# A three-layer graph GRU: another order of VectorE, ScalarE and GpSimd work in steps 1 to 3

### What does this kernel compute?

```python
def reference(x, adj, weight, w_ih, w_hh, b_ih, b_hh):       # x, adj: 64 x 128 x 128
    A = (adj != 0).astype(x.dtype)
    h = jnp.maximum(_layernorm(x, axis=-1), 0.0)
    for i in range(3):
        m = jnp.einsum('bnd,de->bne', h, weight[i])
        aggr = jnp.einsum('bst,bsd->btd', A, m)
        gi, gh = aggr @ w_ih.T + b_ih, h @ w_hh.T + b_hh
        i_r, i_z, i_n = jnp.split(gi, 3, axis=-1)
        h_r, h_z, h_n = jnp.split(gh, 3, axis=-1)
        r, z = sigmoid(i_r + h_r), sigmoid(i_z + h_z)
        n = jnp.tanh(i_n + r * h_n)
        h = (1.0 - z) * n + z * h
    return x + h
```

### What does the change do?

In slots 1 to 3 (`opening`) the order of the queues is another. VectorE: the difference of the last step ahead of the row statistics; `shift` and `square_rows` behind the reset product; mask and statistics of the next group behind the candidate's input. In slot 1 alone, the new state of step 0 ahead of the low part of the aggregate, and the low part of the third layer's weight behind that. ScalarE: the first half of the normalising behind the high part of the aggregate, the second behind the candidate; in slot 1 the state copy and the weight's high part behind the high part of the aggregate. GpSimd: the inverse deviation behind the low part of the state. No instruction is added or taken away.

```diff
--- before.py
+++ after.py
@@ -436,13 +436,18 @@
                 for st in first_steps(s, it, TAKE):
                     if not third:
                         transferred_lo(st)
-                for st in first_steps(s, it, STATISTICS):
-                    inverse_deviation(st)
+                opening = 1 <= s <= 3
+                if not opening:
+                    for st in first_steps(s, it, STATISTICS):
+                        inverse_deviation(st)
                 for st in leaving(s, it):
                     residual(st)
                 for st in gates(s - 1, it):
                     if st.l < L - 1:
                         state_lo(st)
+                if opening:
+                    for st in first_steps(s, it, STATISTICS):
+                        inverse_deviation(st)
 
             run_slots(pool, slot)
 
@@ -577,8 +582,6 @@
                         final_update_gate(st)
                     else:
                         update_gate(st)
-                if s == 1:
-                    v_part_hi(2)
                 if s > 1:
                     for when in ("own", "early"):
                         for st in prepared(s, it, "transpose", when):
@@ -590,26 +593,37 @@
                     centre(EARLY[1])
                     first_state(EARLY[0])
                     act.wait_ge(bias_ready, 1)
-                for st in first_steps(s, it, NORMALISE):
-                    normalise(st, 0)
+                opening = 1 <= s <= 3
+                if not opening:
+                    for st in first_steps(s, it, NORMALISE):
+                        normalise(st, 0)
                 for st in first_steps(s, it, TAKE):
                     transferred_hi(st)
                 for st in gates(s, it):
                     reset_gate(st)
                 if s == 0:
                     v_part_hi(1)
-                if s <= 1:
+                if s == 0:
                     for st in prepared(s, it, "transpose", "early"):
                         take_transposed(st)
                         first_state(st)
+                if s == 1:
+                    take_transposed(EARLY[2])
                 for st in prepared(s, it, "aggregate", "late"):
                     aggregate_hi(st)
+                if s == 1:
+                    first_state(EARLY[2])
+                    v_part_hi(2)
+                if opening:
+                    for st in first_steps(s, it, NORMALISE):
+                        normalise(st, 0)
                 if s == 0:
                     centre(EARLY[2])
                 for st in prepared(s, it, "transpose", "late"):
                     take_transposed(st)
-                for st in first_steps(s, it, NORMALISE):
-                    normalise(st, 1)
+                if not opening:
+                    for st in first_steps(s, it, NORMALISE):
+                        normalise(st, 1)
                 for st in gates(s - 1, it):
                     if st.l < L - 1:
                         state_hi(st)
@@ -791,12 +808,23 @@
                         if st.l == 0:
                             first_state_lo(st)
 
+                def statistics_and_mask():
+                    for st in first_steps(s, it, STATISTICS):
+                        mask(st)
+                        aggregate_statistics(st)
+
+                def shift_and_squares():
+                    for st in first_steps(s, it, NORMALISE):
+                        shift(st)
+                    for st in first_steps(s, it, SQUARES):
+                        square_rows(st)
+
+
+                opening = 1 <= s <= 3
                 first_states_lo("own")
                 if s == 0:
                     aggregate_statistics(EARLY[1])
                     negate_mean(EARLY[1])
-                if s == 1:
-                    v_part_lo(2)
                 for st in prepared(s, it, "aggregate", "own"):
                     aggregate_lo(st)
                 if s == 0:
@@ -805,19 +833,19 @@
                     dve.tensor_tensor(b_rz[:, :], bi[:, 0:2], bh[:, 0:2], ALU.add).then_inc(bias_ready, 1)
                     scale(EARLY[1])
                     row_statistics(EARLY[2])
-                for st in first_steps(s, it, STATISTICS):
-                    row_statistics(st)
-                    mask(st)
-                    aggregate_statistics(st)
-                for st in first_steps(s, it, NORMALISE):
-                    shift(st)
-                for st in first_steps(s, it, SQUARES):
-                    square_rows(st)
+                if not opening:
+                    for st in first_steps(s, it, STATISTICS):
+                        row_statistics(st)
+                    statistics_and_mask()
+                    shift_and_squares()
                 for st in leaving(s, it):
                     square_state(st)
                 for st in gates(s - 1, it):
                     if st.n != FINAL.n:
                         difference(st)
+                if opening:
+                    for st in first_steps(s, it, STATISTICS):
+                        row_statistics(st)
                 for st in gates(s, it):
                     reset_product(st)
                 if s == FINAL.n:
@@ -827,16 +855,24 @@
                     aggregate_statistics(EARLY[2])
                     negate_mean(EARLY[2])
                     v_part_lo(1)
+                if opening:
+                    shift_and_squares()
+                if s == 1:
+                    new_state(EARLY[0])
                 for st in prepared(s, it, "aggregate", "late"):
                     aggregate_lo(st)
                 for st in gates(s - 1, it):
-                    if st.n != FINAL.n:
+                    if st.n not in (0, FINAL.n):
                         new_state(st)
+                if s == 1:
+                    v_part_lo(2)
                 for st in gates(s, it):
                     if st.n == FINAL.n:
                         final_candidate_input(st)
                     else:
                         candidate_input(st)
+                if opening:
+                    statistics_and_mask()
                 if s == 0:
                     scale(EARLY[2])
                 first_states_lo("late")
```

### What does the profiler show before the change?

The page is one execution under the profiler, slowest core; times in us unless marked ns, Lnnn a source line. Parts: engine busy times, 40 slices in busy tenths (PEclk is TensorE's granted clock), DMA queues, the critical chain, the costliest instruction groups (busy, mean ns, idle before and its releaser), DMA issues.

```text
span 285.1 us, 5138 instructions
## 1 busy us (share of the span) xinstructions
PE 272.2 (95%) x1437; PEld 227.0 (80%) x1437; DVE 211.3 (74%) x463; ACT 192.6 (68%) x345; POOL 154.5 (54%) x130
## 2 busy tenths in 40 slices
PE   7895998999999999999999999999999999999991
PEld 7683686888888888888888888888888888888880
DVE  3968876695977877886987877788667775665575
ACT  3673885867668686867678686866877747656632
POOL 2533547365274858466464857465745756543530
PEclk9999999999999999999999999999999999999996
DMA  8392051405025163534527163533416064220023
GB/s 214 90 219 79 1 127 57 113 0 140 10 68 121 42 107 110 94 90 96 124 64 156 40 108 113 88 97 84 66 51 98 37 110 80 32 37 2 2 39 109
DMA packets 104740, 23.65 MB, mean 83 GB/s; under 512 B 83984, under 2 KB 103056, under 8 KB 104720
## 3 DMA queue, kind: packets, MB, share of 16 engines
q1 hardware_dynamic: 103920, 23.02, 37.3%
q10 hardware_dynamic: 800, 0.39, 0.5%
HBM read 15.80 MB, written 7.60 MB: 82 GB/s over the span
## 4 chain that ended last, share of the span: by engine, by line
PE 81%; DVE 7%; DMA 3%; issue 3%; ACT 3%; POOL 1%; SPq 1%; DVEq 0%; ACTq 0%; POOLq 0%
PE ps_g L903 14%; PE ps_r L910 7%; PE ps_r L912 7%; PE ps_r L911 7%; PE ps_z L912 7%; PE ps_z L910 7%; PE ps_z L911 7%; PE ps_t L855 5%; PE ps_hn L910 4%; PE ps_in L910 3%; PE ps_hn L912 3%; PE ps_in L911 3%; PE ps_in L912 3%; PE ps_hn L911 3%; DMA x_all<-in_x_dram 1%
## 5 line engine op out<-in xcount | busy, mean ns | idle before, releaser
L393 POOL TENSOR_TENSOR zd<-z,zd 128x512 f32<-128x512 f32 x47 | 60.1, 1279 | 48.4 <-DVE zd L719 48.1
L706 DVE SCALAR_TENSOR_TENSOR rh<-ps_hn,bh,r 128x512 f32<-128x512 f32 x48 | 36.0, 751 | 47.9 <-ACT r L529 43.4
L399 POOL TENSOR_TENSOR h_lo<-h,h_hi 128x512 fp32r<-128x512 f32 x30 | 38.9, 1297 | 44.5 <-ACT h_hi L569 44.5
L554 ACT ACTIVATE ps_n<-rh,bi 128x512 f32<-128x512 f32 x47 | 32.5, 692 | 16.0 <-DVE rh L712 16.0
L569 ACT CAST h_hi<-h 128x512 fp32r<-128x512 f32 x30 | 18.6, 622 | 34.2 <-DVE h L725 34.1
L529 ACT ACTIVATE r<-ps_r,b_rz 128x512 f32<-128x512 f32 x48 | 32.9, 686 | 10.1 <-PE ps_r L912 9.9
L719 DVE TENSOR_TENSOR zd<-h,ps_n 128x512 f32<-128x512 f32 x46 | 31.5, 684 | 10.2 <-ACT ps_n L554 7.7
L903 PEld LDWEIGHTS ps_g<-mask_all,nat 128*128 128x128 f32 x256 | 33.0, 191 | 5.3 <-ACT nat L505 3.1
L903 PE MATMUL ps_g<-mask_all,nat 128*128 128x128 f32 (+1 forms) x256 | 34.2, 276 | 1.0 <-ACT nat L505 1.0
L697 DVE TENSOR_TENSOR g_lo<-ps_g,g_hi 128x512 fp32r<-128x512 f32 x48 | 33.0, 689 | 1.9 <-ACT g_hi L523 1.7
L523 ACT CAST g_hi<-ps_g 128x512 fp32r<-128x512 f32 x48 | 28.1, 585 | 8.2 <-PE ps_g L903 8.2
(11 more groups left out here) (117 smaller groups left out, 631.4 us busy)
## 6 DMA issues: line engine op xcount, KB each, us to landing
x_all<-in_x_dram SPq DMA_DIRECT2D x16, 256.0 KB, 3.0
adj_raw<-in_adj_dram SPq DMA_DIRECT2D x16, 256.0 KB, 3.3
x_squares<-in_x_dram SPq DMA_DIRECT2D x52, 64.0 KB, 2.3
bounce<-relu_squares SPq DMA_DIRECT2D x13, 256.0 KB, 2.0
h<-bounce SPq DMA_DIRECT2D x52, 64.0 KB, 2.6
out_dram<-x_squares SPq DMA_DIRECT2D x52, 64.0 KB, 2.0
out_dram<-out_rows SPq DMA_DIRECT2D x2, 256.0 KB, 2.5
out_dram<-relu_nat SPq DMA_DIRECT2D x1, 256.0 KB, 2.6
```

The lines of the kernel that those rows point to most:

```text
L393: pool.tensor_tensor(zd[st.ring][:, :], z_sb[st.ring][:, :], zd[st.ring][:, :], ALU.mult) \
L399: pool.tensor_tensor(h_lo[st.l + 1][st.parity][:, :], state(st.l + 1, st)[:, :], h_hi[st.l + 1][st.parity][:, :].bitcast(f32), ALU.subtract) \
L554: act.activation(ps_n[st.n % 2][:, :], rh[st.ring][:, :], ACT.Tanh, bias=bi[:, 2:3]).then_inc(n_done[st.l], 1)
L706: dve.scalar_tensor_tensor(out=rh[st.ring][:, :], in0=ps_hn[:, :], scalar=bh[:, 2:3], in1=r_sb[st.ring][:, :], op0=ALU.add, op1=ALU.mult). ...
```

### What were the times without the change?

| what | value |
| --- | --- |
| time, median of 3 runs | 288.04 us (287.03 to 288.05) |
| profiled execution, its own time | 286.88 us |
| its span | 285.1 us |
| TensorE (PE) busy | 272.2 us, 95% |
| VectorE (DVE) busy | 211.3 us, 74% |
| ScalarE (ACT) busy | 192.6 us, 68% |
| GpSimd (POOL) busy | 154.5 us, 54% |
| TensorE busy in 24 to 36 us | 9.03 us of 12 |
| TensorE busy in 36 to 48 us | 11.12 us of 12 |
| TensorE busy in 60 to 200 us | 140.0 us of 140 |
| one DVE tensor_tensor of 128 x 512 | about 0.68 us |
| one ACT pass of 128 x 512 | 0.57 to 0.69 us |
| one POOL tensor_tensor of 128 x 512 | about 1.28 us |

### Faster or slower?

The edit hardly moved the run time (+0.34%).

The changed kernel took 288.99 us (median of 17 executions, 287.32 to 290.46), the kernel before 288.01 us in the same series: ratio 1.0034, 95% interval 1.0018 to 1.005. A second series gave 287.9 against 288.0 us, ratio 1.0005 (0.9988 to 1.0023). So the change brings nothing, and costs between nothing and about 1 us. The profiled execution of the changed kernel took 287.92 us, its span is 286.1 us; before it was 285.1 us.

The account below looks back on a forecast made before the run. TensorE, gapless from about 48 us, was taken as bound before that by group 3's DRAM bounce, started by the squares. 288.04 - 2.7 (holes) + 2.7 (bounce wait) + 0.3 = 288.3 us; predicted 288.2, between 286.7 and 289.4 us.

Parts of the forecast that it names:

- both early holes: TensorE's waits for VectorE's h_lo (1.54 us) and the first new state (1.45 us); closing them was to gain 2.7 us.
- The lead isn't kept: Steps 4 and 5: TensorE's 2.7 us become waiting, because group 3 comes through the DRAM bounce.
- The squares come about 0.4 us later than 34.20: VectorE's squares of group 3, put behind step 3's reset product, were counted from 34.7 us, some 0.4 us later.
- The transpose comes near 46.0 us: TensorE's transpose behind group 3's transfers, at 45.67 us before, was to come near 46.0 us.
- The way to the other side: Earlier ScalarE and VectorE start brings the squares about 1.8 us sooner, giving 286.2 us; faster by over 0.5% had chance 0.17.

### Why was the prediction right?

The main cause of the outcome: the start of step 5 (steps are counted from 0), behind which TensorE has almost no gaps to make anything up, was set by a chain that TensorE's pace doesn't move, the way of group 3's first state through DRAM, and the change didn't let that chain start sooner. VectorE's transpose of that state within blocks (`square_rows`, "the squares"), with which it begins, started at 34.31 us instead of 34.20. Because of that a real lead of 3 us on TensorE turned into one wait of 3.38 us. When group 3's state was loaded without that chain (raw x, so its values are others), the changed kernel took 284.12 us and the kernel before 287.4 us, both beside 287.77 us for the untouched kernel before.

- *The change closes both early holes (1.54 and 1.45 us) and gives TensorE about 2.7 us by steps 2 and 3.* Right: h_lo ended at 22.5 us and the first new state at 23.1, where 22.6 and 23.2 were forecast; the products of step 2 start 1.7 us sooner, its transpose 3.4 us, the neighbour sums of steps 2 and 3 3.0 us (26.61 against 29.64) and 3.1 us (32.94 against 36.07).
- *The lead isn't kept, since the squares start the chain that sets the transpose of step 5.* Right, as the two runs without that chain show (284.12 against 287.4 us), and a second time from the other end: with only the squares and the half of the normalising that feeds them put back to their old places in the changed kernel, it took 286.04 us, 1.7 us under the kernel before (ratio 0.9934, 0.9912 to 0.9957).
- *The squares come about 0.4 us later than 34.20.* They came 0.11 us later, well within the microsecond of doubt. (The forecast counted them from 34.7 us, which is 0.5 later; its sum took 0.3, which gives 288.3, and the number named was 288.2 us. None of these differences matters against that doubt.) The count along ScalarE's queue held: r of step 3 ended at 33.5 us, where 33.9 was forecast.
- *The transpose comes near 46.0 us.* It came at 46.45, 0.78 us later than before. Of this the squares are 0.11 us. From the store's issue to the load's it was 2.05 us, 0.23 less than before; from the load's first issue to ScalarE's cast 5.39 us, against 4.43 before, which is 0.96 more; the passes behind it took 0.06 less. The sum is 0.78. The last transfers were taken as fixed, and they aren't: what was 4.43 us before and 5.39 in the changed kernel was 5.40 in its second profile, 4.68 and 5.35 in the two profiles with TensorE kept busy in the wait, 5.17 with the squares put back and 5.19 with the new order in slot 1 alone. What makes a microsecond of difference there wasn't found. So it is partly luck that the transpose was missed by less than half a microsecond: the squares were forecast 0.2 to 0.4 us too late, and the transfers' 0.73 us weren't in the forecast at all.
- *The term that was left out is the clock.* A hole of 3.38 us let TensorE fall to 0.50, and the stretch behind the transpose took 0.24 us more than before in one profile and 1.6 us more in another. So the terms of the first profile are 0.78 + 0.24 = 1.02 us, the difference of the spans (286.1 - 285.1 = 1.0). The forecast of 288.2 us had 0.2 us for all that; 288.99 us and, in a second series, 287.9 us were measured. Which of the two a series shows goes with how many executions had a mean clock of 0.985 or less, 11 of 17 in the first and 4 of 11 in the second. That the fall explains the 1 us of the first series is likely, but not shown: with TensorE kept busy through the hole the time was 287.25 and 287.71 us, 0.2 us under the changed kernel in the one series where both ran, within their intervals, and in the second of these, four of 12 executions took over 288.2 us with no mean clock under 0.986.
- *The way to the other side, an earlier start that carries through to the squares, at 286.2 us.* It wasn't what the change did, but its size was near: where squares 1.8 us sooner were priced at 1.8 us, the new order in slot 1 alone (the part of the queues for step 1) brought them 2.2 us sooner, at 32.02 us, and the kernel took 285.6 us, 2.4 less than before, ratio 0.9915 (0.9897 to 0.9933). The lead is made in slot 1; in slots 2 and 3 the new order puts the group that comes through DRAM behind the running steps, and there it is lost.

### What carries over to other kernels?

Before counting a closed hole as gain, follow the next input that comes by a way of its own (here a store to DRAM and a load back) and ask which instruction starts it and whether the change moves that one; the chain of waits of the kernel before names it. When compute engines are reordered, work that starts a long transfer goes ahead of work that only feeds the next step, even if that costs the next step a little: putting the early order in slot 1 alone gained 2.4 us (288.0 to 285.6), putting it in slots 1 to 3 gained nothing. Merging small holes into one long one doesn't spare TensorE's clock either: it fell behind the hole of 3.38 us in both profiles of the changed kernel, and behind two holes of 1.5 us in one of the two profiles with the old order.

### What did the runs show of the hardware?

- TensorE's clock fell to 0.50 behind one idle stretch of 3.38 us in both profiles of the changed kernel, but it was back (1.00) by 48.5 us in one and by 51.4 us in the other. In the kernel with the direct load on the old order it fell behind two short holes, 1.53 and 1.44 us with three products between them; the profile of the kernel before has the same two holes and stayed at 1.00. The Trainium skill's page "TensorE: Matmul & The Clock Gate" (section "Part 1: The HAM clock gate") says of a kernel's start that how many products run slow differs from run to run; these two profiles show the same behind a hole in the middle.
- The same four loads of 64 KB from DRAM, issued in 2.7 us, were ready for ScalarE 4.43 to 5.40 us after the first issue, with the same order of work on the queue around them.
- A store of 256 KB to DRAM took 2.0 us to landing (median of 13 in both kernels; group 3's took 2.3 us before and 2.0 in the changed kernel). The Trainium skill's page "DMA: Bandwidth & Descriptors" (section "Anatomy of one DMA — SWDGE (gpsimd) path") gives about 2.0 us fixed plus the bytes at 436 GB/s for GpSimd's path, an estimate of 2.6 us for this size; the measured 2.0 us, on SyncE's queue, is less, and decides here.
